# A two-direction gated scan and a 16-expert layer on one core: late scan, late gelus, and first logits from raw transposed x

## The chip, the core and the metric

One Trainium2 chip, one NeuronCore of it. The metric is device time of one execution in microseconds (us), the median of several runs. TensorE (PE) multiplies matrices, VectorE (DVE) does elementwise work, reductions and scans, ScalarE (ACT) applies functions, GpSimd (POOL) here issues the indirect transfers (scatters), SyncE (SP) issues plain transfers. Each engine runs its own list of instructions in order; they meet only at semaphores. ACT also issues transfers from its own queue.

## What is computed

`x` has 8 sequences of 256 tokens with 128 features (2048 tokens). Cut to what matters:

```python
xn = layernorm(x)
# attention part: two gated linear recurrences, one forward, one backward
xg = gelu(xn)                                  # tanh form
for direction in (fwd, bwd):
    p = xg @ Wx + bx
    a = sigmoid(p @ Wga + bga) * sigmoid(a_logit)
    xin = sqrt(1 - a * a) * (sigmoid(p @ Wgx + bgx) * p)
    h = linear_scan(a, xin)                    # along the 256 tokens
    out_direction = h @ Wo + bo
y = gelu((out_fwd + out_bwd) / 2 + xn) @ ld_W + ld_b + xn
# expert part: every token goes to its 2 best of 16 experts, 320 places each
logits = xn @ gate_w.T
z = for each expert e: gelu_exact(rows_e @ w1[e]) @ w2[e]   # 128 -> 256 -> 128
result = x + y + (z of both choices, weighted by their probabilities)
```

## The kernel before

Tokens lie in 16 tiles of 128 (`j`). They are loaded and normalised in five loads, `LOADS` = tiles 0-1, 2-3, 4-7, 8-11, 12-15. They are routed in four groups, `GROUPS` = tiles 0-1, 2-3, 4-7, 8-15. The recurrences work on four chunks of 512 tokens (`NC` = 4, `chunk(c)`), two sequences each.

**Front.** Per load, DVE takes statistics (`statistics`, `variances`), ACT the root (`root`), DVE the reciprocal (`deviations`, which also makes `shift` for ACT), and DVE or ACT the normalised rows (`normalise`). PE transposes them (`transpose_rows_in`), ACT copies the result to `xn_t` (`copy_out`), and PE multiplies `xn_t` by the gate weights (`logits`). DVE then clamps the logits at `SAT` = 17.5, takes the two largest with their numbers (`choose`), PE counts how many earlier tokens chose the same expert (`ranks`), and DVE turns that into a slot (`place`). Each choose, rank and place goes group by group. In between PE runs dummy products (`keep_warm`).

**Scatter.** POOL waits per group for `s_slot`, and per tile for `s_slots_empty[i]`: the five transfers that first fill the slot table with a mark (SP, `empty_slots`). It then scatters each tile's rows twice (2 choices) to `slot_rows`: 32 indirect transfers. When all have landed (`s_sent`), SP loads the experts' rows back (`xe`).

**Recurrences.** `projections(c)`, `gates(c, d)`, ACT's sigmoids and roots, DVE's `decays(c)`, then `scan(c)` (two multiplications and two scans, one per direction), then `outputs(c)` on PE on top of `twice_xn(c)` (2 xn), and ACT's gelu of half of that plus a bias into `xg_t` (line 554). All four chunks are done before the first expert product: PE waits `s_g` = 4 there. DVE then adds x and the normalised rows into `acc` (line 834, one instruction over 2048 columns).

**Experts.** Eight pairs of experts, five result tiles a pair. The first pair has its own code (`early_transposes`, `early_up`, `early_down`: lines 1075, 1084, 1101), the others `transpose_rows`, `up`, `down` (1039, 1049, 1064). ACT does their gelus, DVE copies results to `ye`, POOL scatters each tile to `choice_rows` (`return_tile`, line 396): 40 indirect transfers.

**Tail.** PE computes the last linear layer into four PSUM banks (lines 1153 to 1159, `LD`), then 24 and 8 dummy products with a wait for `s_back` ahead of each lot, then adds the weighted expert results of 8 of the 16 tiles through diagonal matrices (line 1176), which ACT copies and sends out. DVE does the other 8 tiles (lines 899, 903). SP and ACT load the expert results `back` once all returns have landed.

Of the kernel before, what the change touches and what calls it, by code (L numbers as in the profile page):

```python
# [6 lines left out]
def rglru_moe(nc, x_in, w_att, w_gate, cols_in, ldb_in, w1_in, w2_in, y_out):  # L7
# [11 lines left out]
    ALU = mybir.AluOpType  # L19
# [13 lines left out]
    LOADS = [(0, 2), (2, 4), (4, 8), (8, 12), (12, 16)]  # L33

# [41 lines left out]
    with ctx:  # L76
# [16 lines left out]
        wgate = sb("wgate", [P, E])  # L93
        cols = sb("cols", [P, 10])
# [44 lines left out]
        s_x = [sem(f"s_x{i}") for i in range(len(LOADS))]  # L139
        s_wts = sem("s_wts")  # L140
# [44 lines left out]
        s_o_ps = sem("s_o_ps")  # L185
        s_g = sem("s_g")
# [4 lines left out]
        s_xe_early = [sem(f"s_xe_early{i}") for i in range(3)]  # L191
# [37 lines left out]
        PROJ = [4, 5]  # L229
        ROUTE = [6, 7]  # L230
        OUT = [4, 5, 6, 7]
        NORM = [6, None, 2, 0]
        IN = [6, 6, 2, 0]

# [12 lines left out]
        LD = [0, 1, 2, 3]  # L247
# [20 lines left out]
        def _(sp):  # L268
# [10 lines left out]
            sp.dma_start(wgate[:], w_gate).then_inc(s_wgate, 16)  # L279
# [74 lines left out]
        def _(pool):  # L354
# [10 lines left out]
            nc.gpsimd.memset(ones[:], 1.0).then_inc(s_cst, 1)  # L365
            then_wait(nc.gpsimd.memset(before[:], 0.0))
# [61 lines left out]
        def _(act):  # L428
            for i in (1,):
                start, end = LOADS[i]  # L430
                act.dma_start(x[:, start:end, :], x_ap[:, start:end, :]).then_inc(s_x[i], 16)

# [37 lines left out]
            def normalise(i):  # L470

                act.wait_ge(s_shift, i)
# [6 lines left out]
            load_table(ACT.Sqrt)  # L479
            root(0)  # L480
            root(1)
            copy_out(0)
# [122 lines left out]
            expert(it, 3)  # L605

# [24 lines left out]
        def _(dve):  # L631
# [36 lines left out]
            def deviations(i):  # L668
# [4 lines left out]
                if 0 < i < 4:  # L673
                    nc.vector.scalar_tensor_tensor(shift[:, js], mv[:, js, 0], -1.0, rstd[:, js],
                                                   ALU.mult, ALU.mult).then_inc(s_shift, 1)
# [5 lines left out]
            def choose(g):  # L681
# [5 lines left out]
                then_wait(nc.vector.tensor_scalar(logit[:, js, :], logit_ps[g], SAT, None, ALU.min))  # L687
# [42 lines left out]
            dve.wait_ge(s_cst, 4)  # L730
            choose(0)
            variances(2)
            place(0)
            deviations(2)
            statistics(3)
            variances(3)
            choose(1)
            deviations(3)
            statistics(4)
            place(1)  # L740
# [26 lines left out]

            decays(0)
            place(3)
# [24 lines left out]

            scan(0)
            decays(2)
            decays(3)
            scan(1)
            scan(2)
            scan(3)  # L800
# [33 lines left out]
            nc.vector.tensor_tensor(acc[:], x[:], rows[:, :, 0:P], ALU.add).then_inc(s_base, 1)  # L834
# [10 lines left out]
            for i in range(SHARED):  # L845
                dve.wait_ge(s_xe_early[i], 32)
            dve.wait_ge(s_xe_early[SHARED], 48)
# [32 lines left out]
            results(it, 1)  # L880
            keep_tags(it, 1)
# [328 lines left out]
```

## Time and profile before

| | before |
|---|---|
| median of 3 runs | 135.43 us (134.13 to 138.11) |
| profiled execution, its own time | 135.0 us |
| its span in the trace | 133.2 us |
| PE busy | 118.0 us (89%) |
| POOL busy | 72.6 us (55%) |
| DVE busy | 73.2 us (55%) |
| ACT busy | 64.3 us (48%) |
| PE's share of the chain of work that ended last | 49% (DMA 13%, DVE 12%) |
| DMA share of the 16 engines in four stretches of 3.3 us, from 3.3 to 16.7 us | 1.02, 0.96, 1.05, 0.69 |

The span is what the trace covers; 1.8 us of the execution's own time lie around it. PE's busy share counts dummy products and pipelined ends. No engine's share tells what bounds the kernel, since the three stages have different limits; the timeline of each engine and the waits in it do.

### The profile page before, as it was taken

What the parts mean: (1) busy time and instruction counts of PE and PEld (TensorE: products, weight loads), DVE (VectorE), ACT (ScalarE), POOL (GpSimd) and SP (SyncE); (2) the same over time, 40 slices, a digit from 0 to 9 for tenths busy, and PEclk for the clock granted to TensorE, in tenths of its full rate; (3) what the DMA queues carried; (4) which work ended last, traced back from release to release, by engine and by line L of the source; (5) the groups of instructions that cost most, each with busy time, mean ns of one, the idle gap of its engine ahead of it and who ended that gap; (6) DMA issues with size and microseconds to landing.
All of it is one profiled execution on the core that took longest, in us unless ns stands there. A gap on an engine that the chain in (4) does not pass through costs nothing.

```text
span 133.2 us, 2103 instructions
## 1 busy us (share of the span) xinstructions
PE 118.0 (89%) x614; PEld 76.6 (57%) x614; DVE 73.2 (55%) x260; ACT 64.3 (48%) x117; POOL 72.6 (55%) x85
## 2 busy tenths in 40 slices
PE   2979997999599891986999999999999999999980
PEld 1344646454144340432986987979779777564670
DVE  6689980887908879999441514425144231210382
ACT  4155997774789989964514042240422493000021
POOL 5004778777877878000076478777787777860000
PEclk9999999999999999999999999999999999999999
DMA  3999659781111111125068848568483111114984
GB/s 66 367 291 378 255 208 387 195 284 60 42 62 40 60 40 62 29 70 118 7 144 226 239 96 244 169 173 231 146 261 125 36 52 35 52 35 90 378 321 158
DMA packets 17691, 20.75 MB, mean 156 GB/s; under 512 B 2799, under 2 KB 13298, under 8 KB 17682
## 3 DMA queue, kind: packets, MB, share of 16 engines
q1 hardware_dynamic: 9730, 10.52, 25.6%
q10 hardware_dynamic: 5648, 5.90, 14.2%
q0 software_dynamic: 2304, 4.23, 9.6%
q8 instruction: 4, 0.07, 0.2%
q14 instruction: 5, 0.04, 0.1%
HBM read 10.61 MB, written 10.56 MB: 159 GB/s over the span
## 4 chain that ended last, share of the span: by engine, by line
PE 49%; DMA 13%; DVE 12%; issue 9%; ACT 7%; POOL 5%; POOLq 1%; ACTq 1%; DVEq 0%
PE ps L1064 13%; PE ps L1049 8%; PE ps L946 8%; PE ps L937 6%; POOL choice_rows L396 5%; DMA back<-choice_rows 5%; DVE gate_x L792 4%; PE ps L956 3%; DMA w<-w_d 3%; PE ps L927 3%; DMA x<-x_d 2%; PE ps L1039 2%; PE ps L1084 2%; ACT L445 2%; PE ps L917 2%
## 5 line engine op out<-in xcount | busy, mean ns | idle before, releaser
L396 POOL DMA_INDIRECT choice_rows<-ye,tags x40 | 38.9, 972 | 26.9 <-DVE ye L851 13.1
L387 POOL DMA_INDIRECT slot_rows<-rows,slot x32 | 31.8, 993 | 18.6 <-issue 10.1
L565 ACT ACTIVATE hid<-ps 128x640 f32<-128x640 f32 x14 | 9.8, 703 | 28.5 <-PE ps L1049 28.5
L956 PE MATMUL ps<-ones 128*128 128x512 bf16 x72 | 19.8, 411 | 2.4 <-POOL expert_id L370 2.4
L1064 PE MATMUL ps<-w,hid 128*128 128x128 f32 x168 | 21.3, 278 | 0.3 <-DMA w<-w_d 0.3
L1064 PEld LDWEIGHTS ps<-w,hid 128*128 128x128 f32 x168 | 19.8, 192 | 2.8 <-ACT hid L565 1.5
L1049 PE MATMUL ps<-xe_t,w 128*128 128x320 f32 x56 | 16.4, 437 | 0.0
L946 PE MATMUL ps<-proj,watt 128*128 128x512 f32 x32 | 14.5, 595 | 0.6 <-DVE gate_x L758 0.6
L956 PEld LDWEIGHTS ps<-ones 128*128 128x128 bf16 x72 | 7.4, 107 | 10.0 <-issue 2.5
L1049 PEld LDWEIGHTS ps<-xe_t,w 128*128 128x128 f32 x56 | 10.1, 190 | 3.6 <-DVE xe_t L809 0.2
L819 DVE COPY ye<-ps 128x256 f32<-128x256 f32 (+1 forms) x14 | 6.8, 491 | 9.8 <-PE ps L1064 9.4
L946 PEld LDWEIGHTS ps<-proj,watt 128*128 128x128 f32 x32 | 6.0, 190 | 8.5 <-issue 8.3
L445 ACT ACT_TABLE_LOAD x8 | 10.3, 1283 | 1.3 <-PEq L1203 1.2
L625 ACT COPY acc<-ps 128x256 f32<-128x256 f32 x4 | 1.5, 372 | 18.1 <-PE ps L1176 18.1
L792 DVE TENSOR_TENSOR_SCAN gate_x<-decay,ps 128x512 f32<-128x512 f32 x8 | 9.3, 1200 | 0.0
L937 PE MATMUL ps<-xg_t,watt 128*128 128x512 f32 x16 | 7.8, 612 | 1.4 <-ACT proj L467 1.4
L809 DVE COPY xe_t<-ps 128x640 f32<-128x640 f32 x7 | 5.8, 824 | 3.5 <-PE ps L1039 3.4
L829 DVE SCALAR_TENSOR_TENSOR tags<-xe,second 128x5 int32<-128x5 int32 x8 | 1.3, 162 | 11.1 <-SPq L332 11.1
L512 ACT ACTIVATE ps<-ps,cols 128x512 f32<-128x512 f32 x8 | 5.3, 659 | 3.9 <-PE ps L946 3.9
L950 PE MATMUL ps<-xn_t,twice 128*128 128x512 f32 x8 | 4.0, 605 | 3.1 <-DVE gate_x L792 3.1
L758 DVE TENSOR_TENSOR gate_x<-ps,proj 128x512 f32<-128x512 f32 x8 | 5.5, 689 | 2.0 <-ACT ps L512 2.0
L891 DVE TENSOR_TENSOR acc<-acc,ps 128x256 f32<-128x256 f32 x4 | 1.7, 422 | 8.5 <-PE ps L1159 8.5
(105 smaller groups left out, 174.3 us busy)
## 6 DMA issues: line engine op xcount, KB each, us to landing
w<-w_d ACTq DMA_DIRECT2D x16, 256.0 KB, 3.5
slot_rows<-empty_rows SPq DMA_DIRECT2D x5, 520.0 KB, 6.7
choice_rows<-zeros SPq DMA_DIRECT2D x1, 2048.0 KB, 9.7
xe<-slot_rows SPq DMA_DIRECT2D x15, 97.5 KB, 2.5
back<-choice_rows SPq DMA_DIRECT2D x4, 256.0 KB, 5.7
back<-choice_rows ACTq DMA_DIRECT2D x4, 256.0 KB, 6.1
xe<-slot_rows SPq DMA_DIRECT2D x15, 65.0 KB, 2.5
x<-x_d SPq DMA_DIRECT2D x3, 256.0 KB, 5.9
```

The lines of the kernel that those rows point to most:

```text
L387: pool.indirect_dma_start(slot_rows, bass.IndirectOffsetOnAxis(slot[:, k, j:j + 1], 0), rows[:, j, 0:ROW], None, bounds_check=NSLOT - 1, o ...
L396: pool.indirect_dma_start(choice_rows, bass.IndirectOffsetOnAxis(tags[:, r, n:n + 1], 0), ye[:, r, n, :], None, bounds_check=last_id, oob_ ...
L445: nc.scalar.activation(unused[:, tables[0]:tables[0] + 1], consts[:, 1:2], func)
L565: nc.scalar.activation(hid[:, o, :, o * HALF:o * HALF + CAP], ps[:, HID[o]:HID[o] + FB, 0:CAP], ACT.Gelu).then_inc(s_gelu, 1)
L792: nc.vector.tensor_tensor_scan(gate_x[:, d, way], decay[:, d, way], ps[:, b + d, there], 0.0, ALU.mult, ALU.add).then_inc(s_h, 1)
L809: nc.vector.tensor_copy(xe_t[:, r, :], xet_ps).then_inc(s_xet, 1)
L819: nc.vector.tensor_copy(ye[:, r, tiles, :], bank(RES[o], n * P).rearrange("p (n d) -> p n d", d=P)).then_inc(s_y, 1)
L937: mm(bank(PROJ[d]), watt[:, W_X + d, :], xg_t[:, chunk(c)], start=True, stop=True).then_inc(s_pj_ps, 1)
L946: mm(bank(GATE[2 * d + n]), watt[:, w + d, :], proj[:, d, chunk(c)], start=True, stop=True).then_inc(s_gate_ps, 1)
L956: mm(bank(b), ones[:], ones[:].unsqueeze(1).to_broadcast([P, 4, P]), start=True, stop=True)
L1049: last = mm(ps[:, HID[o] + b, 0:CAP], w1[:, r, o, b * P:(b + 1) * P], xe_t[:, r, o * CAP:(o + 1) * CAP], start=True, stop=True)
L1064: last = mm(result_ps(tile), hid[:, o, b, n * P:(n + 1) * P], w2[:, r, o, b, :], start=(b == 0 and (o == 0 or n > 0)), stop=(b == FB - 1 a ...
```

## The change

1. A second copy of the first four tiles of x comes in already transposed (`x_t`, 2 transfers of 128 KB). The gate weights are loaded on ACT's queue, ahead of x load 1. POOL builds `centre` (identity minus 1/128). PE multiplies it with the gate weights, ACT copies the result (`wgate_c`): gate columns with their mean taken out. The logits of loads 0 and 1 are x_t times these columns, without normalised rows; DVE multiplies them by `rstd` in the clamp (one instruction per tile instead of one per group).
2. Load 0 is now normalised by ACT, not DVE. The orders of DVE, ACT and PE in the front are rewritten; `place(3)` comes ahead of `decays(0)`, `ranks(3)` inside `gates(0)`.
3. `scan(3)`, `twice_xn(3)` and `outputs(3)` go behind the experts: `scan(3)` on DVE in the last pair of experts, the products into PE's tail between its first and second block.
4. Chunks 0 to 2 leave PSUM by an Identity; their tanh gelus come in one lot in ACT's list after the last expert gelu, with a table load. The table load for the expert gelu now stands ahead of the three Identities.
5. The additions into `acc` are four instructions ahead of `scan(0)`. The first pair's rows come by four transfers instead of seven, and its semaphores are two.

```diff
@@ sync
             load_x(0)
-            sp.dma_start(wgate[:], w_gate).then_inc(s_wgate, 16)
+            sp.dma_start(x_t[:, LOADS[0][0] * P:LOADS[0][1] * P],
+                         xt_in[:, LOADS[0][0] * P:LOADS[0][1] * P]).then_inc(s_x_t[0], 16)
             load_x(2)
...
-            for g in range(2 * SHARED):
-                load_parts(0, 0, 0, g, g + 1, s_xe_early[g // 2])
-            load_parts(0, 0, 0, PARTS - 1, PARTS, s_xe_early[SHARED])
-            load_parts(0, 0, 1, 0, PARTS, s_xe_early[SHARED])
-            load_parts(0, 0, 1, 1, PARTS - 1, s_xe_early[SHARED])
+            for o in range(2):
+                for first in range(2):
+                    load_parts(0, 0, o, first, PARTS - first, s_xe_early[o])
@@ gpsimd
+            then_wait(nc.gpsimd.memset(centre[:], -1.0 / P))
+            nc.gpsimd.affine_select(out=centre[:], in_=centre[:], compare_op=ALU.not_equal, fill=1.0 - 1.0 / P, base=0,
+                                    pattern=[[-1, P]], channel_multiplier=1).then_inc(s_cst, 1)
@@ scalar
+            act.wait_ge(s_centred_ps, 1)
+            nc.scalar.copy(wgate_c[:], centred_ps).then_inc(s_centred, 1)
             root(0)
             root(1)
+            normalise(0)
             copy_out(0)
             normalise(1)
...
-            load_table(ACT.Gelu_apprx_tanh)
-            for c in range(NC):
+            load_table(ACT.Gelu)
+            for c in range(SOON):
 
                 act.wait_ge(s_o_ps, c + 1)
-                nc.scalar.activation(xg_t[:, chunk(c)], bank(OUT[c]), ACT.Gelu_apprx_tanh,
-                                     scale=0.5, bias=bo_half[:]).then_inc(s_g, 1)
-
-            load_table(ACT.Gelu)
+                nc.scalar.activation(xg_t[:, chunk(c)], bank(OUT[c]), ACT.Identity,
+                                     scale=0.5, bias=bo_half[:]).then_inc(s_raw, 1)
...
+            load_table(ACT.Gelu_apprx_tanh)
+            act.wait_ge(s_raw, SOON)
+            for c in range(SOON):
+                nc.scalar.activation(xg_t[:, chunk(c)], xg_t[:, chunk(c)], ACT.Gelu_apprx_tanh).then_inc(s_g, 1)
+            for c in range(SOON, NC):
+                act.wait_ge(s_o_ps, c + 1)
+                nc.scalar.activation(xg_t[:, chunk(c)], bank(OUT[c]), ACT.Gelu_apprx_tanh,
+                                     scale=0.5, bias=bo_half[:]).then_inc(s_g, 1)
@@ vector
+                if g < RAW:
+
+                    dve.wait_ge(s_rstd, g + 1)
+                    for j in range(js.start, js.stop):
+                        last = nc.vector.tensor_scalar(logit[:, j, :], logit_ps[g][:, j - js.start, :], rstd[:, j:j + 1],
+                                                       SAT, ALU.mult, ALU.min)
+                    then_wait(last)
...
             statistics(1)
             deviations(0)
-            for j in range(*LOADS[0]):
-                normalise(0, j)
+            dve.wait_ge(s_cst, 5)
+            choose(0)
             variances(1)
+            place(0)
             deviations(1)
             statistics(2)
...
+            dve.wait_ge(s_xet, NP + 1)
+            for c in range(SOON, NC):
+                scan(c)
             keep_tags(it, 1)
@@ tensor
             outputs(0)
-            pe.wait_ge(s_h, 4)
+            outputs(1)
             twice_xn(2)
-            twice_xn(3)
-            for c in range(1, NC):
-                outputs(c)
+            outputs(2)
...
-            pe.wait_ge(s_g, NC)
+            pe.wait_ge(s_raw, SOON)
...
+            for c in range(SOON, NC):
+                twice_xn(c)
             for c, n in enumerate(PE_PIECES):
                 start, end = PIECES[n]
+                pe.wait_ge(s_g, c + 1)
+                if c == 1:
+                    for late in range(SOON, NC):
+                        outputs(late)
```

DVE's list in the front, before, from the reciprocal of load 0 on (`rows` is the normalised rows; with `top` they hold the chosen numbers, `ps` is PSUM):

```order
L671 RECIPROCAL rstd<-std 128x2
L678 TENSOR_SCALAR rows<-x,mv,rstd 128x128 x2
L665 BN_AGGR mv<-stats 128x2 x2
L671 RECIPROCAL rstd<-std 128x2
L674 SCALAR_TENSOR_TENSOR shift<-mv,rstd 128x2
L659 BN_STATS stats<-x 128x6 x4
L687 TENSOR_SCALAR logit<-ps 128x32
L689 MAX top<-logit 128x8 x2
```

And the same place after the change:

```order
L699 RECIPROCAL rstd<-std 128x2
L702 SCALAR_TENSOR_TENSOR shift<-mv,rstd 128x2
L719 TENSOR_SCALAR logit<-ps,rstd 128x16 x2
L725 MAX top<-logit 128x8 x2
L729 MAX_INDEX rows<-top,logit 128x8 x2
L731 TENSOR_TENSOR chosen<-expert_id,rows 128x2x32
L736 TENSOR_TENSOR mask<-chosen 128x32
L693 BN_AGGR mv<-stats 128x2 x2
L745 TENSOR_TENSOR rank_k<-chosen,ps 128x2x32
```

Choosing group 0 moved ahead of the variances of load 1 and of the statistics of load 2, and the slots of group 0 directly behind those variances.

ACT's list at its start, before:

```order
L453 ACTIVATE std<-mv,consts 128x2 x2
L458 COPY xn_t<-ps 128x256
L475 ACTIVATE rows<-x,shift,rstd 128x128 x2
L458 COPY xn_t<-ps 128x256
L453 ACTIVATE std<-mv,consts 128x4
```

And after:

```order
L498 COPY wgate_c<-ps 128x16
L470 ACTIVATE std<-mv,consts 128x2 x2
L492 ACTIVATE rows<-x,shift,rstd 128x128 x2
L475 COPY xn_t<-ps 128x256
L492 ACTIVATE rows<-x,shift,rstd 128x128 x2
```

Both roots (`std`, loads 0 and 1) stand ahead of the normalised rows of load 0, which have come to ACT from DVE.

PE's list behind the last expert products (`w,hid`), after the change (before, the same blocks without the rows of 991, 1064 and 1066):

```order
L1106 MATMUL ps<-w,hid 128x128 x12
L991 MATMUL ps<-xn_t,twice 128x512
L1202 MATMUL ps<-ldb,one_row 128x512
L1204 MATMUL ps<-acc,ident 128x256
L1208 MATMUL ps<-watt,xg_t 128x128 x4
L1064 MATMUL ps<-gate_x,watt 128x512
L1066 MATMUL ps<-gate_x,watt 128x512
L1202 MATMUL ps<-ldb,one_row 128x512
```

Three products of 512 columns have come into this list, each in two passes; the 32 dummy products behind the four blocks are as they were.

## Rows read from the trace of the kernel before

**Rows 1.** The page, GB/s moved by the DMA engines in 40 slices of 3.33 us
```profile
GB/s 66 367 291 378 255 208 387 195 284 60 42 62 40 60 40 62 29 70 118 7 144 226 239 96 244 169 173 231 146 261 125 36 52 35 52 35 90 378 321 158
```

**Rows 2.** POOL's timeline: start us, us, engine, line, operation, operands, count, [idle before]
```profile
14.64 0.97 POOL L387 DMA_INDIRECT slot_rows<-rows,slot  x1 [0.67 <-issue]
...
52.44 0.97 POOL L387 DMA_INDIRECT slot_rows<-rows,slot  x1 [0.30 <-issue]
66.56 0.97 POOL L396 DMA_INDIRECT choice_rows<-ye,tags  x1 [13.15 <-DVE ye L851]
...
118.19 0.97 POOL L396 DMA_INDIRECT choice_rows<-ye,tags  x1 [0.30 <-issue]
```

**Rows 3.** SP's timeline at the fourth fill of the slot table
```profile
6.64 1.39 SPq L274 DMA_DIRECT2D slot_rows<-empty_rows  x1
```

**Rows 4.** The same transfer, asked by tile: issue to landing
```profile
DMA to landing us min/median/max: 7.2/7.2/7.2
```

**Rows 5.** DVE's timeline, front, scans and last pair of experts
```profile
7.99 0.19 DVE L687 TENSOR_SCALAR logit<-ps 128x32 f32<-128x32 f32 x1 [0.30 <-PE ps L927]
...
9.64 0.22 DVE L709 TENSOR_TENSOR rank_k<-chosen,ps 128x64 f32<-128x64 bf16 x1
...
10.41 0.16 DVE L718 SCALAR_TENSOR_TENSOR slot<-part,place_e 128x4 int32<-128x4 int32 x1
...
11.68 0.38 DVE L665 BATCH_NORM_AGGREGATE mv<-stats 128x2 f32<-128x6 f32 x4
...
13.43 0.16 DVE L674 SCALAR_TENSOR_TENSOR shift<-mv,rstd 128x4 f32<-128x4 f32 x1
13.52 0.86 DVE L659 BATCH_NORM_STATS2 stats<-x 128x6 f32<-128x128 f32 x4
...
40.53 0.69 DVE L788 TENSOR_TENSOR ps<-ps,gate_x 128x512 f32<-128x512 f32 x1 [3.54 <-issue]
...
56.94 0.69 DVE L788 TENSOR_TENSOR ps<-ps,gate_x 128x512 f32<-128x512 f32 x1
...
58.20 2.32 DVE L792 TENSOR_TENSOR_SCAN gate_x<-decay,ps 128x512 f32<-128x512 f32 x2
...
107.75 0.17 DVE L829 SCALAR_TENSOR_TENSOR tags<-xe,second 128x5 int32<-128x5 int32 x1 [3.39 <-SPq L332]
...
129.97 0.61 DVE L903 SCALAR_TENSOR_TENSOR acc<-back,weight,acc 128x128 f32<-128x128 f32 x2
```

**Rows 6.** PE's timeline: first products, handover to the experts, tail
```profile
2.37 3.17 PE L956 MATMUL ps<-ones 128*128 128x512 bf16 x7 [2.37 <-POOL expert_id L370]
...
7.21 0.67 PE L927 MATMUL ps<-wgate,xn_t 128*128 128x16 f32 x4
...
63.04 1.13 PE L1084 MATMUL ps<-xe_t,w 128*128 128x128 f32 x8 [1.13 <-DVE xe_t L840]
...
108.19 1.12 PE L1153 MATMUL ps<-ldb,one_row 1*128 1x512 f32 x2
...
118.38 7.07 PE L956 MATMUL ps<-ones 128*128 128x512 bf16 x32
125.28 2.00 PE L1176 MATMUL ps<-back,diag 128*128 128x128 f32 x16
```

**Rows 7.** ACT's timeline: front, last chunk's gelu, last copy
```profile
6.22 0.30 ACT L453 ACTIVATE std<-mv,consts 128x2 f32<-128x2 f32 x1 [1.03 <-DVE mv L665]
...
6.94 0.88 ACT L475 ACTIVATE rows<-x,shift,rstd 128x128 f32<-128x128 f32 x2
...
15.86 1.28 ACT L445 ACT_TABLE_LOAD   x1
...
21.29 0.58 ACT L458 COPY xn_t<-ps 128x512 f32<-128x512 f32 x1 [0.59 <-PE ps L917]
...
61.73 0.69 ACT L554 ACTIVATE xg_t<-ps,bo_half 128x512 f32<-128x512 f32 x1 [2.01 <-PE ps L1022]
...
130.15 0.37 ACT L625 COPY acc<-ps 128x256 f32<-128x256 f32 x1 [0.93 <-PE ps L1176]
```

More of the change, by code:

```diff
@@ L139, in rglru_moe @@
         s_x = [sem(f"s_x{i}") for i in range(len(LOADS))]
+        s_x_t = [sem(f"s_x_t{i}") for i in range(RAW)]
+        s_centred_ps = sem("s_centred_ps")
+        s_centred = sem("s_centred")
         s_wts = sem("s_wts")
@@ L190, in rglru_moe @@
         s_xe = [sem(f"s_xe{r}") for r in range(2)]
-        s_xe_early = [sem(f"s_xe_early{i}") for i in range(3)]
+        s_xe_early = [sem(f"s_xe_early{o}") for o in range(2)]
         s_xet_early_ps = sem("s_xet_early_ps")
@@ L431, in _ @@
                 act.dma_start(x[:, start:end, :], x_ap[:, start:end, :]).then_inc(s_x[i], 16)
+                act.dma_start(x_t[:, start * P:end * P], xt_in[:, start * P:end * P]).then_inc(s_x_t[i], 16)
             def load_w1(it, r):
@@ L766, in decays @@
                                                 ALU.mult).then_inc(s_sq, 1)
+            place(3)
             decays(0)
-            place(3)
             decays(1)
@@ L793, in scan @@
                                                  ALU.mult, ALU.add).then_inc(s_h, 1)
+            for c in range(NC):
+                js = slice(c * TC, (c + 1) * TC)
+                nc.vector.tensor_tensor(acc[:, js, :], x[:, js, :], rows[:, js, 0:P], ALU.add).then_inc(s_base, 1)
             scan(0)
@@ L797, in _ @@
             decays(3)
-            scan(1)
-            scan(2)
-            scan(3)
+            for c in range(1, SOON):
+                scan(c)
             dve.sem_inc(s_xet, 1)
@@ L844, in _ @@
                     ins.then_inc(s_xet, 1)
-            for i in range(SHARED):
-                dve.wait_ge(s_xe_early[i], 32)
-            dve.wait_ge(s_xe_early[SHARED], 48)
+            for o in range(2):
+                dve.wait_ge(s_xe_early[o], 32)
             keep_tags(0, 0)
@@ L880, in _ @@
             results(it, 1)
+            dve.wait_ge(s_xet, NP + 1)
+            for c in range(SOON, NC):
+                scan(c)
             keep_tags(it, 1)
@@ L924, in logits @@
                     pe.wait_ge(s_slot, g - 1)
-                pe.wait_ge(s_xnt, i + 1)
+                if i < RAW:
+                    pe.wait_ge(s_x_t[i], 16)
+                    pe.wait_ge(s_centred, 1)
+                else:
+                    pe.wait_ge(s_xnt, i + 1)
                 for j in range(*LOADS[i]):
-                    last = mm(logit_ps[g][:, j - start, :], xn_t[:, j * P:(j + 1) * P], wgate[:], start=True, stop=True,
-                              skip_group_check=True)
+                    last = mm(logit_ps[g][:, j - start, :], (x_t if i < RAW else xn_t)[:, j * P:(j + 1) * P],
+                              (wgate_c if i < RAW else wgate)[:], start=True, stop=True, skip_group_check=True)
                 if LOADS[i][1] == end:
@@ L971, in ranks @@
                 last.then_inc(s_rank, 1)
-            pe.wait_ge(s_cst, 4)
-            keep_warm(PROJ[0], 7)
-            transpose_rows_in(0)
+            pe.wait_ge(s_cst, 5)
+            keep_warm(PROJ[0], 3)
             pe.wait_ge(s_wgate, 16)
+            mm(centred_ps, centre[:], wgate[:], start=True, stop=True).then_inc(s_centred_ps, 1)
             keep_warm(PROJ[0], 2)
             logits(0)
+            logits(1)
+            keep_warm(PROJ[0], 1)
+            transpose_rows_in(0)
+            ranks(0)
+            keep_warm(PROJ[0], 2)
             transpose_rows_in(1)
-            keep_warm(PROJ[0], 1)
-            ranks(0)
-            logits(1)
             keep_warm(PROJ[0], 5)
+            ranks(1)
+            keep_warm(PROJ[0], 2)
             transpose_rows_in(2, 2)
-            ranks(1)
             keep_warm(PROJ[0], 2)
@@ L999, in _ @@
             gates(0, 0)
+            ranks(3)
             gates(0, 1)
-            ranks(3)
             projections(2)
```

46 lines of the change are left out of this document (26 added, 20 removed).

## The prediction

> **What bounds the kernel now.** I read the chain's shares first, where PE leads with about half, and then each engine's timeline, because the chain changes hands. The reader is to see three stages.
>
> Up to about 61 us the work goes through front, gates and scans: DVE's last scan ends at 60.52 (58.20 + 2.32) [rows 5], ACT starts on PE's last output product at 61.73 and ends its gelu at 62.42, and the first expert product starts at 63.04 [rows 6, 7]. The other arm, POOL's 32 scatters, ends at 53.41 [rows 2]; it has time to spare.
>
> From the first return at 66.56 to the last, issued at 118.19, POOL makes 40 in 51.63 us, 1.32 us each [rows 2]. PE starts its tail at 108.19, 10 us ahead of POOL's last return [rows 6]. So POOL sets the end, and it is shifted by what the first expert product is shifted by.
>
> In the tail PE works without a pause: four blocks from 108.19 to 118.38 (10.19), 32 dummy products in 6.90, then the weighted sums from 125.28 [rows 6]. That row carries no wait: the data came just before. DVE's last addition ends at 130.58 [rows 5] and ACT's last copy at 130.52 [rows 7], with the same sort of output transfer behind them. So any delay of the sums on PE, beyond nothing, delays the end.
>
> **The change, part by part.**
>
> *First logits.* Before, DVE starts choosing group 0 at 7.99 and the slots are done at 10.57 [rows 5]. After, PE starts later, since it waits for one more constant: POOL's two added instructions are an estimated 0.6 us (between nothing and 0.9; no row shows them alone), so 2.97. Three dummy products at 0.43 each (the first seven start within 3.17 minus the tail of the last, 0.2 [rows 6]), 0.25 for the centred columns, two dummies 0.85, and two tiles of logits 0.67 [rows 6] give 5.4 + 0.67 = 6.1. ACT's small copy lies beside the two dummies. The transposed x, issued at the place of the gate weights, should be there by 5. So choosing starts 1.9 us earlier.
>
> But the gain is lost at once. DVE chooses until 7.5 (9.28 - 7.99 = 1.3, plus 0.1 for the second clamp; I place the end where rows 5 show the rank product at 9.64, less 0.3 for four variances [rows 5]). Only then come `variances(1)` (0.25), and ACT has `root(1)` queued ahead of the rows of load 0: 0.30 and 0.88 [rows 7], until 9.0. Transposes and rank products take 0.6, and DVE stands meanwhile, with every later statistic behind it. Slots start at 9.65 and take 0.93 (9.64 to 10.57 [rows 5]): **slots of group 0 at 10.6, as before.**
>
> *What that does to POOL.* Nothing good: the third scatter starts at 14.64, and it was held by the fourth fill of the slot table, issued at 6.64 and landed 7.2 later, at 13.8 [rows 2 to 4]. The added 256 KB share these engines; bounds are nothing and 0.7 us (256 KB at the 378 GB/s of the front's busiest slice [rows 1]), I take 0.4. 53.41 becomes 53.8, far ahead of need. The Trainium skill ("DMA: Bandwidth & Descriptors", Issuing engines are not separate DMA queues) says that transfers from SP, ACT and POOL end on the same 16 engines and interleave; by it moving the gate weights to ACT's queue buys no bandwidth, and the 0.7 is the term to take. Neither value reaches the sum.
>
> *DVE, ACT and PE in the front.* Before, load 3's `shift` is ready at 13.59 [rows 5], 3.0 us behind the first slots. After, between these two also stand: statistics of loads 2 and 4 (0.86 each), variances of load 2 (0.3), its deviations (0.3), the slots of group 1 (0.93), a clamp (0.1) and a wait for ranks(1) (0.1): 3.45. So shift(3) comes at 17.05. ACT goes straight from there through rows and root to its table load: 15.86 [rows 7] becomes 19.0, 3.1 later. PE recovers some: with the transposes of load 4 ahead of `logits(3)`, its wait for ACT's last copy (0.6, the copy at 21.29 [rows 7]) lies behind other work. I take **2.3 us** for the gates and all behind them, with bounds 0.5 (all but the table's own slip absorbed) and 3.4 (nothing recovered). From there on PE is full, so nothing gives it back. `place(3)` ahead of `decays(0)` costs nothing: DVE waits 3.5 us ahead of `scan(0)` at 40.53 [rows 5]. The same hole takes the four additions, 2.3 us.
>
> *Handover.* One scan less is 3.58 us (56.94 to 60.52 [rows 5]). Scan(2) ends at 56.94 + 2.3 = 59.2. Behind it ACT can start 1.2 later (61.73 after 60.52 [rows 5, 7]), ACT's Identity takes what the gelu took, 0.7, and with 0.2 for semaphores and weights (an estimate; 0.04 to 0.3 stand between such steps) the first expert product starts at 61.4. Against 63.04 that is **1.65 us earlier**, and POOL's whole chain with it. ACT's table for the experts is loaded while PE still computes.
>
> *Tail.* PE gets 3 products in two passes of 0.43, thus 2.6 us, between 108.19 and the dummies, whose number stays. `scan(3)` on DVE (3.6) starts at about 104.0 and its end at 107.6 meets the wait for tags at 107.75 [rows 5]: free, and if that cover were gone POOL would still not need the result for 5 us. ACT's gelus (a table load 1.28 and four times 0.6) end ahead of PE's blocks. But the sums start 2.6 later. Before, they were spread to 130.1 by the data's arrival; after, all data are there, and 32 products at 0.12 take 3.9: 125.28 + 2.6 + 3.9 = 131.8, ACT's last copy ends at 132.2 instead of 130.52. Against DVE's 130.58 the end is **1.65 us later** (bounds: nothing and 2.6).
>
> On the table load the Trainium skill ("ScalarE: Activation LUTs", What ACT_TABLE_LOAD costs) gives about 2.66 us with a drain. By that, ACT's first late gelu would end 1.4 us later and PE's first block would wait some 0.5. The row has 1.28, and the sum goes by it.
>
> **Sum.** 135.0 (the profiled execution) - 1.65 + 1.65 = 135.0. That execution is 0.4 under the median of the runs shown; I say 135.1.
>
> **The rivals.**
>
> *A. The front does not slip.* If the shift is about 0.5 at the gates, the first expert product comes 3.5 us earlier: 135.0 - 3.5 + 1.65 = 133.2, and with no slip at all 132.7. For it: before, ACT has short waits in the front. Against: DVE had no wait between 7.99 and its slots of group 1.
>
> *B. The tail's products are free.* If the data come later than PE's dummies, 135.0 - 1.65 = 133.4. Against: the 7.07 us row is followed at once by the sums.
>
> *C. PE's clock rises late; slower.* The first seven dummies went at 0.43 each, the 32 in the tail at 0.216 [rows 6]: the lower of its two levels, 1.2 GHz, against 2.4. Before, PE was busy from 2.37 nearly throughout until then. After, it starts later and stands from about 7.0 to 8.6 and again to 11.5. If the lower level holds until ranks(2), the five dummies ahead of ranks(1) cost 1.1 more, transposes and logits 0.9: 137.0. It turns slower by over 2% where the level still holds at `projections(1)`, since PE is full from there on and each us costs another half: 138.1 and up. Beside this, the Trainium skill ("TensorE: Matmul & The Clock Gate", What's actually happening) says that the default state is throttled and that activity releases it; by that rule a front with holes is where this would happen.
>
> *D. The scatters become the bound.* They need a slip of over 2 us at the slot fills or at group 2's slots, which come at 21.5 where POOL wants them at 22. Then about 136.
>
> **How the numbers follow.** Forecast (both terms within 1 us) 0.55, A 0.17, B 0.10, C 0.12, D 0.06. The range 132.6 to 137.4 takes in A, B, most of D and the first half of C. Faster by over 2% is under 132.7: the far half of A, or A with B, 0.13. Slower by over 2% is over 138.1: the far half of C and a little of D, 0.09. The rest, 0.78, is within 2%, about what a measurement of this kernel can tell from no change.
>
> **What would show it.** Slots of group 0 at 10.6 and DVE idle for about 1.9 us ahead of the rank product; the third scatter at 14.6 to 15.3; ACT's gelu table load near 19; the first expert product near 61.4; POOL's last return issued near 116.5; PE's blocks, with the late products among them, over about 12.8 us; ACT's last copy some 1.6 us behind DVE's last addition. A load table near 16, or a wait of PE ahead of its sums, would make it wrong to the fast side, dummies at 0.43 behind 12 us to the slow side.

## The result and the profile after

| | before | after |
|---|---|---|
| median of 4 runs each | 135.06 us (134.13 to 138.11) | 136.84 us (136.68 to 137.60) |
| profiled execution, its span | 135.0, 133.2 us | 136.78, 135.0 us |
| PE's share of the chain that ended last | 49% | 74% |
| scans ahead of the experts end | 60.52 | 60.20 |
| first expert product | 63.04 | 62.82 |
| POOL's last return issued | 118.19 | 118.06 |
| ACT's last copy, DVE's last addition end | 130.52, 130.58 | 132.16, 130.20 |

Ratio 1.020, 95% interval 1.014 to 1.026: **the change makes the kernel 1.8 us slower**. That it is slower is clear of the noise; whether by more than 2% is not. The forecast was no change, 135.1. Some executions of this program are slower as a whole, whatever the kernel, and the ratios here and below leave them out on both sides.

The page of the kernel after: PE's granted clock in 40 slices of 3.4 us, and the shares of the chain.

```profile
PEclk9999999999999999869999999999999999999999
...
PE 74%; ACT 8%; DMA 7%; DVE 4%; issue 3%; POOL 1%; ACTq 0%; POOLq 0%; DVEq 0%
```

PE's share rose from 49% to 74% because the last stretch of the chain is now PE alone; before, it went through POOL's last return and the loads behind it.

DVE's timeline, the lines that answer to [rows 5]: start, us, engine, line, operands, in brackets the idle time ahead.

```profile
6.27 0.38 DVE L719 TENSOR_SCALAR logit<-ps,rstd 128x16 f32<-128x16 f32 x2 [0.17 <-PE ps L968]
...
7.75 0.24 DVE L693 BATCH_NORM_AGGREGATE mv<-stats 128x2 f32<-128x6 f32 x2
9.72 0.22 DVE L745 TENSOR_TENSOR rank_k<-chosen,ps 128x64 f32<-128x64 bf16 x1 [1.73 <-PE ps L1010]
...
10.50 0.17 DVE L754 SCALAR_TENSOR_TENSOR slot<-part,place_e 128x4 int32<-128x4 int32 x1
...
14.67 0.22 DVE L745 TENSOR_TENSOR rank_k<-chosen,ps 128x64 f32<-128x64 bf16 x1 [0.81 <-PE ps L1010]
...
17.69 0.16 DVE L702 SCALAR_TENSOR_TENSOR shift<-mv,rstd 128x4 f32<-128x4 f32 x1
...
57.88 2.32 DVE L826 TENSOR_TENSOR_SCAN gate_x<-decay,ps 128x512 f32<-128x512 f32 x2
...
129.59 0.61 DVE L940 SCALAR_TENSOR_TENSOR acc<-back,weight,acc 128x128 f32<-128x128 f32 x2
```

The reader sees the forecast's chain: choosing begins 1.7 us earlier, DVE then stands 1.73 us for ACT's root and rows, and the slots of group 0 are done at 10.67, where they were at 10.57. What the forecast did not have is the size of the wait ahead of 14.67: it had 0.1 there, and it is 0.81.

ACT's timeline, the answers to [rows 7]:

```profile
19.74 1.28 ACT L462 ACT_TABLE_LOAD   x1
...
24.48 0.58 ACT L475 COPY xn_t<-ps 128x512 f32<-128x512 f32 x1
...
106.49 1.28 ACT L462 ACT_TABLE_LOAD   x1
107.79 0.20 ACT L462 ACTIVATE unused<-consts 128x1 f32<-128x1 f32 x1
107.89 1.65 ACT L629 ACTIVATE xg_t<-xg_t 128x512 f32<-128x512 f32 x3
...
131.79 0.37 ACT L653 COPY acc<-ps 128x256 f32<-128x256 f32 x1 [0.52 <-PE ps L1224]
```

The table load has slipped by 3.88 (15.86 before), the copy of `xn_t` by 3.19 (21.29 before). The late gelus start 1.4 us behind the start of their table load.

PE's timeline, the answers to [rows 6]:

```profile
2.95 1.46 PE L997 MATMUL ps<-ones 128*128 128x512 bf16 x3 [2.95 <-POOL expert_id L385]
...
8.76 0.86 PE L954 MATMUL ps<-ident,rows 128*128 128x128 f32 x2 [0.97 <-ACT rows L492]
...
11.52 0.86 PE L954 MATMUL ps<-ident,rows 128*128 128x128 f32 x2 [0.97 <-ACT rows L492]
12.17 2.34 PE L997 MATMUL ps<-ones 128*128 128x512 bf16 x5
...
16.10 0.59 PE L997 MATMUL ps<-ones 128*128 128x512 bf16 x2
...
55.65 1.21 PE L1064 MATMUL ps<-gate_x,watt 128*128 128x512 f32 x2 [1.97 <-DVE gate_x L826]
56.76 2.07 PE L1066 MATMUL ps<-gate_x,watt 128*128 128x512 f32 x2
58.63 1.70 PE L991 MATMUL ps<-xn_t,twice 128*128 128x512 f32 x2
60.16 1.02 PE L1064 MATMUL ps<-gate_x,watt 128*128 128x512 f32 x2
...
62.82 1.16 PE L1126 MATMUL ps<-xe_t,w 128*128 128x128 f32 x8 [0.56 <-ACT xg_t L574]
...
89.29 1.57 PE L1106 MATMUL ps<-w,hid 128*128 128x128 f32 x12 [0.73 <-DMA w<-w_d]
...
108.25 1.02 PE L991 MATMUL ps<-xn_t,twice 128*128 128x512 f32 x2
...
121.11 7.07 PE L997 MATMUL ps<-ones 128*128 128x512 bf16 x32
128.02 3.73 PE L1224 MATMUL ps<-back,diag 128*128 128x128 f32 x32
```

And one line of the kernel before:

```profile
9.90 1.24 PE L956 MATMUL ps<-ones 128*128 128x512 bf16 x5
```

Three things stand here. The five dummies at 12.17 take 2.34 us, 0.43 each as in [rows 6] at the start; in the kernel before the same five took 1.24. So PE works at the lower of its levels (1.2 GHz, not 2.4) until about 15.5, where before it had left it by about 8. At 55.65 to 60 it falls back for a while: `outputs(1)` and `twice_xn(2)` take 2.07 and 1.70 where 1.02 to 1.12 is usual. And from 108.25 PE runs without a pause to the last sum, which is 2.0 us too late for DVE's side.

### The profile page after: what moved, and what is told of

It reads as the page before. It is cut to its first block, busy times and chain, and to the rows that moved or that the text cites. A ratio compares the mean times of both kernels' runs of the same rounds, so it can differ in the third digit from the quotient of the medians.

```text
span 135.0 us, 2125 instructions
## 1 busy us (share of the span) xinstructions
PE 121.0 (90%) x616; PEld 78.5 (58%) x616; DVE 73.4 (54%) x264; ACT 66.9 (50%) x123; POOL 74.2 (55%) x87
## 4 chain that ended last, share of the span: by engine, by line
PE 74%; ACT 8%; DMA 7%; DVE 4%; issue 3%; POOL 1%; ACTq 0%; POOLq 0%; DVEq 0%
PE ps L1106 12%; PE ps L997 11%; PE ps L1091 8%; PE ps L987 8%; DMA w<-w_d 7%; PE ps L978 5%; PE ps L1202 3%; PE ps L1066 3%; PE ps L1224 3%; PE ps L968 3%; PE ps L1208 3%; PE ps L954 2%; PE ps L1126 2%; PE ps L1064 2%; PE ps L1081 2%
## 5 line engine op out<-in xcount | busy, mean ns | idle before, releaser
L402 POOL DMA_INDIRECT slot_rows<-rows,slot x32 | 32.7, 1022 | 19.0 <-DVE slot L754 10.1
L997 PE MATMUL ps<-ones 128*128 128x512 bf16 x72 | 21.4, 430 | 2.9 <-POOL expert_id L385 2.9
L954 PE MATMUL ps<-ident,rows 128*128 128x128 f32 x16 | 4.7, 334 | 1.9 <-ACT rows L492 1.9
L1064 PE MATMUL ps<-gate_x,watt 128*128 128x512 f32 x8 | 4.3, 616 | 2.0 <-DVE gate_x L826 2.0
L532 ACT ACTIVATE decay<-ps,cols 128x512 f32<-128x512 f32 x8 | 5.5, 687 | 1.0 <-PE ps L987 1.0
```

The source lines that it names most:

```text
L402: pool.indirect_dma_start(slot_rows, bass.IndirectOffsetOnAxis(slot[:, k, j:j + 1], 0), rows[:, j, 0:ROW], None, bounds_check=NSLOT - 1, o ...
L532: nc.scalar.activation(dst, bank(GATE[2 * d + n]), ACT.Sigmoid, bias=cols[:, b + d:b + d + 1]).then_inc(s_gate, 1)
L954: last = nc.tensor.transpose(xnt_bank(i)[:, n * P:(n + 1) * P], rows[:, start + n, 0:P], ident[:])
L997: mm(bank(b), ones[:], ones[:].unsqueeze(1).to_broadcast([P, 4, P]), start=True, stop=True)
```

## The experiments

Twelve runs. The first column after the time (a median) is the ratio to the kernel before, run beside it on the same chip, with its 95% interval. The chips are not the same for all rows, so the ratios compare two rows better than their times do. The other columns are read from the timelines of one profiled execution each, in us of the span. "Tail begins" is PE's first product behind the last expert product.

| kernel | time | ratio | first expert product | tail begins | ACT's last copy | DVE's last addition |
|---|---|---|---|---|---|---|
| after | 136.84 | 1.020 (1.014, 1.026) | 62.82 | 108.25 | 132.16 | 130.20 |
| e1 fewer tail dummies | 135.2 | 0.999 (0.994, 1.005) | 63.72 | 108.76 | 130.59 | 130.63 |
| e2 late part only | 133.17 | 0.984 (0.975, 0.993) | 59.68 | 104.15 | 128.06 | 126.47 |
| e12 the same again | 135.51 | 0.994 (0.986, 1.001) | 62.66 | 106.94 | 130.85 | 129.17 |
| e3 front part only | 139.75 | 1.034 (1.023, 1.045) | 66.95 | 112.66 | 134.53 | 134.70 |
| e4 variances first | 135.48 | 0.999 (0.992, 1.005) | 61.78 | 106.77 | 130.68 | 129.32 |
| e7 two dummies, not five | 136.75 | 1.016 (1.009, 1.023) | 62.69 | 108.18 | 132.09 | 129.72 |
| e9 holes filled | 135.87 | 1.002 (0.997, 1.008) | 62.53 | 107.29 | 131.20 | 129.66 |
| e5 dummies ahead of `outputs(1)` | 137.48 | 1.021 (1.012, 1.029) | 62.87 | 108.68 | 132.59 | 130.36 |
| e6 e2 with e1's tail | 133.91 | 0.995 (0.987, 1.003) | 61.44 | 107.55 | 128.87 | 128.59 |
| e11 e6 with e5's dummies | 133.39 | 131.16 to 135.07 in four runs, no ratio | 59.12 | 104.40 | 126.24 | 126.43 |
| e8 e4, e5, e7 and e1 together | 133.68 | 0.992 (0.983, 1.001) | 60.62 | 106.01 | 127.63 | 127.69 |
| e10 e4, e9, e5 and e1 together | 133.12 | 0.982 (0.974, 0.991) | 60.81 | 105.37 | 128.00 | 127.86 |

### The tail: e1

From the kernel after:

```diff
-            keep_warm(HID[1] + 1, 24)
+            keep_warm(HID[1] + 1, 12)
```

> The changed kernel with 20 instead of 32 dummy products ahead of the last weighted sums on PE; 12 x 0.216 us is the 2.6 us that the late products added. Theory (PE's tail sets the end): the sums start near 125.4 instead of 128.02, ACT's last copy falls from 132.16 to about 130.3, level with DVE's last addition at 130.20, and the kernel takes 1.6 to 1.9 us less, about 135.0 us. Rival (POOL's returns and the loads behind them set the end, PE only follows): no change, 136.8 us, with PE waiting for data where the dummies were.

Measured 135.2, so 1.6 us less than the kernel after. ACT's last copy and DVE's last addition now end level, at 130.59 and 130.63, although the experts began 0.9 us later in this execution. In all seven profiled executions with the late products and all 32 dummies (after, e2, e4, e5, e7, e9, e12), ACT's last copy ends 23.91 us behind the beginning of PE's tail, to the hundredth. So with 32 dummies nothing but PE's arrival at its tail sets the time; DVE's last addition, which waits for POOL's returns, ends 1.4 to 2.4 us ahead of that copy. With 20 it is 21.83 in e1, and the data set the end again. The tail's term of the forecast, 1.65, is confirmed in sign, place and size.

### One half at a time: e2, e12, e3

e2 is the kernel before with the change's points 3 to 5 (late scan, products and gelus, Identity, four additions, the first pair's loads); e3 has points 1 and 2 alone. Their cores:

```diff
 e2 (front as before)
-            pe.wait_ge(s_g, NC)
+            pe.wait_ge(s_raw, SOON)
 e3 (recurrences and tail as before)
+            choose(0)
             variances(1)
+            place(0)
```

> The kernel before with only the late part of the change (scan 3, its output products and the gelus behind the experts, the four additions, the four transfers for the first pair); its front is that of before. Theory (the front slip ate the early end of the scans, the tail gives 1.65 back): first expert product near 59.3 instead of 63.04 or 62.82, POOL's first return near 63, end 3.7 - 1.65 = 2.1 us under before, about 133.0 us (0.985 of before). Rival (the late work itself costs: DVE's scan in the last pair holds tags and returns, or scatters now bind the handover): first expert product at 60.5 or later, or gaps between POOL's last returns, and 134.5 us or more.

> The kernel before with only the front part of the change (transposed x, centred columns, the new orders of DVE, ACT and PE). Theory: everything behind the gates slips by 3.2 us as in the changed kernel, nothing gives it back, first expert product near 66.2, about 138.3 us (1.023 of before). Rival (the slip is absorbed by waits between gates and experts): first expert product near 64, 136 us or less.

e2 comes out at 133.17, a gain of 1.6%; e3 at 139.75, a loss of 3.4% and 1.4 us more than expected: its scans end 3.9 us behind those of the kernel before, not 3.2, and its expert stage takes 45.71 us from the first product to the tail, not 45.15. The late half does what the forecast priced: the first expert product comes 3.4 us earlier (one scan less is 3.58) and the tail gives 1.6 back. PE's timeline of e2:

```profile
52.16 1.12 PE L1031 MATMUL ps<-gate_x,watt 128*128 128x512 f32 x2 [1.97 <-DVE gate_x L800]
53.27 1.13 PE L1033 MATMUL ps<-gate_x,watt 128*128 128x512 f32 x2
...
58.87 0.44 PE L1084 MATMUL ps<-ident,xe 128*128 128x128 f32 x2 [0.98 <-DMA xe<-slot_rows]
59.68 1.13 PE L1093 MATMUL ps<-xe_t,w 128*128 128x128 f32 x8 [0.37 <-DVE xe_t L849]
...
117.01 7.07 PE L967 MATMUL ps<-ones 128*128 128x512 bf16 x32
```

The same wait of 1.97 us stands ahead of the same product as in the kernel after, and the two products behind it keep their 1.12: the wait alone does not bring the fall of the clock. A second wait is new: at 58.87 PE stands 0.98 us for the experts' rows, which SP can load only behind POOL's last scatter. ACT's last Identity ended at 58.62, so without that wait the first expert product would come about 1.0 us earlier (an estimate: in the kernel after it starts 0.05 behind the end of that Identity). With the old front the scatters are close to binding; in e11 below, whose last scatter is issued 0.8 us earlier (52.60 after 53.40), the rows are there in time.

e12, the same kernel on another chip, is a warning.

> The late part of the change alone once more, on the same chip as the two versions beside it, to compare them: 133.2 as before, first expert product at 59.7, ACT's last copy 1.8 us behind DVE's last addition.

Measured 135.51 and a first expert product 3 us later; the interval of its ratio takes in 1. PE's timeline of e12 and its windows (columns: stretch, its length, busy us of PE, PE's loads, DVE, ACT and POOL, granted clock, DMA share, GB/s):

```profile
10.54 2.29 PE L967 MATMUL ps<-ones 128*128 128x512 bf16 x5
...
24.88 3.55 PE L948 MATMUL ps<-xg_t,watt 128*128 128x512 f32 x4
```

```profile
8.00:14.60 6.60, 6.19 (x22) 3.17 (x22) 5.92 (x43) 2.51 (x7) 2.19 (x3) 1.00 1.00 359
...
24.00:31.00 7.00, 7.00 (x19) 3.67 (x20) 3.51 (x30) 4.47 (x8) 5.48 (x6) 0.76 0.34 100
```

With the front untouched, PE stayed at its lower level until about 14.6 (about 8 in e2), and it fell again at 24 to 31, where the products of `projections(1)` took 3.55 us (1.96 in the kernel before). So both the late rise and the later fall can come without the new front. Of the five profiled executions with the old front the rise came by about 8 in four and at 14.6 in one; of the seven with the new front and unfilled holes it came at 14 to 17.5 in all. A median of this kernel hangs on that, and e2's gain is 0.6 to 1.6% by the two comparisons.

### The front: e4, e7, e9

e4, from the kernel after, on DVE:

```diff
             deviations(0)
+            variances(1)
             dve.wait_ge(s_cst, 5)
             choose(0)
-            variances(1)
```

> The changed kernel with one line moved: DVE takes the variances of load 1 ahead of choosing group 0 instead of behind it. Theory (ACT's second root, queued ahead of the rows of load 0, waits for those variances, and DVE then stands 1.7 us ahead of the rank product): rank product of group 0 at about 8.3 instead of 9.72, ACT's gelu table load at 18.3 instead of 19.74, about 135.4 us. Rival (the slip comes from DVE's longer list and the slow first products on PE, not from that wait): table load at 19.2 or later, 136.5 us or more.

135.48, 1.4 us less. The wait ahead of the first rank product falls from 1.73 to 0.48, as ACT's root of load 1 no longer waits for the choosing:

```profile
8.84 0.22 DVE L745 TENSOR_TENSOR rank_k<-chosen,ps 128x64 f32<-128x64 bf16 x1 [0.48 <-PE ps L1010]
```

The table load comes 0.9 earlier, though the first logits were 0.5 later here. The forecast's reason why the early choosing gains nothing is shown.

e7, from the kernel after, on PE ahead of `ranks(1)`:

```diff
-            keep_warm(PROJ[0], 5)
+            keep_warm(PROJ[0], 2)
             ranks(1)
```

> The changed kernel with 2 instead of 5 dummy products ahead of the rank products of group 1. Theory (with PE still at its lower clock these five took 2.34 us instead of 1.24 and held the rank products, DVE stood 0.81 us for them): rank product of group 1 on DVE near 13.9 instead of 14.67, ACT's gelu table load near 19.0 instead of 19.74, 0.8 us less, about 136.0 us. Rival (fewer dummies only put off the rise of PE's clock and the later products pay it back): table load at 19.6 or later, 136.8 us or more.

136.75, no gain. DVE's wait of 0.81 is gone and `shift` of load 3 comes 0.7 earlier (17.00), but PE then stays slow for longer: the transposes of load 2 with their dummies run at the lower level until about 17.5, not 15.5, and the table load comes later than in the kernel after (20.27). That the fewer dummies put off the rise is not shown: e5, whose front is that of the kernel after, rose at about 17 too, and e8 and e4, which differ in the front by just these three dummies, both at about 14.3.

e9 does the opposite: it fills PE's two waits of 0.97 us.

```diff
             logits(1)
-            keep_warm(PROJ[0], 1)
+            keep_warm(PROJ[0], 3)
             transpose_rows_in(0)
             ranks(0)
-            keep_warm(PROJ[0], 2)
+            keep_warm(PROJ[0], 4)
             transpose_rows_in(1)
```

> The kernel after, with two dummy products more in each of its two early holes on TensorE: ahead of the transposes of load 0 (one becomes three, the wait of 0.97 us ahead of 8.76) and behind ranks(0) (two become four, the wait of 0.97 ahead of 11.52). The dummies end about when the awaited rows come. Theory 1, that TensorE's late rise to its higher level (15.5 us after, about 7.6 us before) comes from its being idle in these holes: the five dummies ahead of ranks(1), 2.34 us in the kernel after, go in 1.2 to 1.5; DVE's wait of 0.81 ahead of its rank product of group 1 goes; ACT's table load comes at about 18.5 instead of 19.74, the first expert product at about 61.7 instead of 62.8, time 135.7 against 136.8. Rival, that the start which is 0.6 us later and other things set the clock: the five dummies still take 2.34, and time is 136.8 to 137.2 (the added dummies can only be in the way).

135.87, 1.0 us less with four products more. PE's timeline of e9:

```profile
9.25 0.86 PE L954 MATMUL ps<-ident,rows 128*128 128x128 f32 x2 [0.23 <-ACT rows L492]
...
10.03 1.86 PE L997 MATMUL ps<-ones 128*128 128x512 bf16 x4
12.01 0.71 PE L954 MATMUL ps<-ident,rows 128*128 128x128 f32 x2
12.56 1.24 PE L997 MATMUL ps<-ones 128*128 128x512 bf16 x5
```

The five dummies take 1.24 again, and DVE's wait of 0.81 is gone. From the first logits to `shift` of load 3, DVE needs 10.62 us (6.77 to 17.39) where the kernel after needs 11.42 (6.27 to 17.69), e1, e3 and e5 11.40 to 11.43: exactly 0.8. That the low level cost DVE some 0.8 us is shown twice, as the wait goes with fewer dummies (e7) and with faster ones (e9). That the holes kept the level low is borne out but not settled: with both filled it ended at about 12.2 in e9 and 12.5 in e10, with one or both open at 14 to 17.5 in seven executions; but each kernel was profiled once, and e2 and e12, the same kernel, lie 6.6 us apart. The gain at the table load was less than expected (0.26, not 1.2), because the first logits came 0.5 later in this execution (0.8 less 0.5). Of the 1.0 us, 0.3 came by the first expert product and 0.7 between it and the tail, where e9 waits 0.21 for `w` and the kernel after 0.73. So only the 0.3 belong to the front.

### The fall at 55 us: e5, e6, e11

e5, from the kernel after:

```diff
             outputs(0)
+            pe.wait_ge(s_gate, 4 * NC)
+            keep_warm(GATE[1], 8)
             outputs(1)
```

> The changed kernel with 8 dummy products on PE in its wait ahead of the output products of chunk 1 (PE stands there from 53.7 to 55.65, and products that take 0.43 each elsewhere took up to twice that from 55.65 to 60.2). Theory (PE's clock fell to its lower level behind that wait and the slow products delay the handover by 0.8 us): products at 0.43 throughout, first expert product near 62.0 instead of 62.82, about 136.0 us. Rival (the clock falls with the long pattern of work before it, not with that wait, since the kernel with the late part alone has the same wait of 1.97 us and no fall): slow products again, 136.8 us.

137.48: **no gain**. The fall is gone in this execution, but the rise in the front came still later (about 17), which took the table load to 20.45. What the fall costs is read over many runs better than in this one: from ACT's table load in the front to the first expert product there are 42.42 us in the four profiled executions without the fall (e5, e7, e8, e10), and 42.94 to 43.19 in the four with it (after, e1, e4, e9). So it costs 0.5 to 0.8. That these dummies prevent it is not shown. In the four executions that have them (e5, e8, e10, e11) there is no fall here; of the eight that have this wait without them, five fall (after, e1, e4, e6, e9) and three do not (e2, e7, e12).

e6 is e2 with e1's edit of the tail, e11 is e6 with e5's dummies.

> The late part of the change alone, with 20 instead of 32 dummy products ahead of the last weighted sums. Theory: the two terms add up, handover 3.4 us earlier as with 32 dummies (first expert product at 59.7), sums at 121.4 instead of 123.9, ACT's last copy level with DVE's last addition, 1.6 us less than the 133.2 of the late part with 32: 131.5 us (0.972 of before). Rival (fewer dummies let PE's clock fall ahead of the sums, or the data come later than 121.4): 132.5 us or more.

> The late part of the change alone (late scan, products and gelus), with 12 instead of 24 dummies in the tail and eight dummies in the wait ahead of outputs(1). Theory: the tail edit is worth 1.6 us as it was on the kernel after, and the same edit on the late part alone gave only -0.3 to +0.7 because TensorE's clock fell in it before the experts; with the clock held by the dummies the first expert product is at 59.7 and the time is 133.2 - 1.6 = 131.6. Rival, that the late part alone gains nothing from a shorter tail because the last transfers set the end: 133.2, with ACT's last copy still level with DVE's last addition.

e6 missed its 131.5 by 2.4 us. The tail edit worked there (last copy and last addition 0.3 apart, 1.6 in e2), but PE's granted clock fell twice ahead of the experts:

```profile
PEclk9999999689999999769999999999999999999999
```

e11's profiled execution took 131.16, the shortest of the study, with no fall and the last copy and addition level; two of its four took 134.8 and 135.1 at a lower mean clock. The mechanism expected for it is there when the clock holds; that the dummies hold it is not shown, and with this spread nothing follows from the median.

### All mends together: e8, e10

e8 is the kernel after with the edits of e4, e7, e5 and e1; e10 has e9's edit in place of e7's:

```diff
 e10, against e8
-            keep_warm(PROJ[0], 1)
+            keep_warm(PROJ[0], 3)
...
-            keep_warm(PROJ[0], 2)
+            keep_warm(PROJ[0], 4)
             transpose_rows_in(1)
-            keep_warm(PROJ[0], 2)
+            keep_warm(PROJ[0], 5)
             ranks(1)
```

> The changed kernel with all four edits at once: variances of load 1 first, 2 dummies ahead of the rank products of group 1, 8 dummies in the wait ahead of the output products of chunk 1, and 20 instead of 32 in the tail. Theory: the parts add up: 135.5 (variances first) less 1.6 (tail) less 0.6 (ranks) less 0.5 to 0.8 (clock), about 132.6 us, still behind the late part alone with fewer dummies, since about 1 us of the slip stays. Rival (the front is then no longer a loss): 131.5 us or less.

> The kernel after with everything together: variances(1) ahead of choose(0) on DVE, the two early holes on TensorE filled with two dummies each, eight dummies in the wait ahead of outputs(1), and 12 instead of 24 dummies ahead of the second wait in the tail. If the lower clock in the front is what is left of the slip: table load of ACT at about 17.5, first expert product at about 60.3, last return at about 115.5, ACT's last copy level with DVE's last addition at about 127.2, time 132.5. Rival, that the rise of the clock does not hang on the holes: table load about 18.8, time 133.5 to 134.2, as with fewer dummies instead of more.

133.68 (expected 132.6) and 133.12. e10 beats both kernels: ratio 0.982 (0.974 to 0.991), 3.7 us below the kernel after in median. Its table load came at 18.39, not at the expected 17.5, and its first expert product at 60.81, not at 60.3. DVE's timeline of e10 shows why:

```profile
9.15 0.22 DVE L745 TENSOR_TENSOR rank_k<-chosen,ps 128x64 f32<-128x64 bf16 x1 [1.32 <-PE ps L1010]
```

This wait is 0.51 in e8. With the variances first, ACT's rows of load 0 are done at 7.28, and the three dummies that fill the first hole hold PE until 8.41. From the first logits to `shift` of load 3 e10 needs 10.07 us and e4 10.01: what the filling gives at the second wait (0.81 in e4, gone here) it costs at the first (0.48 in e4). e8, with fewer dummies and none added, needs 9.27. e10's end stands level: ACT's last copy at 128.00, DVE's last addition at 127.86. e8's interval ends at 1.001, and between e8 and e10 nothing is shown.

Nor does e10 show a gain of the new front. Its counterpart with the old one is e11, on the same chip, with the same late part, tail and gap dummies: 133.39 in median, 131.16 at best where e10 has 132.7, and a first expert product at 59.12, 1.7 us ahead of e10's.

## Why the prediction was wrong

The sign was missed: forecast 135.1, no change beyond 2%; measured 136.84, slower by 1.4 to 2.6%. The time lies inside the range, near where the rival C (the clock rises late) put it with the lower level holding until `ranks(2)`, 137.0, at a chance of 0.12. The level was gone at about 15.5, earlier than that; the fall at 55 to 60 and the expert stage, which C did not have, made up the rest. So it is luck that the sum of C fits. The forecast's own sign for the slow side, dummies at 0.43 behind 12 us, was there (12.17).

**Right.** Slots of group 0 at 10.67 (forecast 10.6), and why: undoing the order (e4) gives the time back. Choosing from 6.27 (6.1). Third scatter at 14.43, just ahead of the 14.6 to 15.3 forecast; the added 256 KB cost nothing that shows there. (DVE waits 1.30 us for x at 5.36, where it took those statistics at 4.78 before; which of the moved transfers does it is not shown.) The additions and `place(3)` hidden. PE's recovery of 0.8 between table load and gates: 0.69 (3.88 to 3.19). The tail: ACT's last copy ends 1.96 behind DVE's last addition (1.65), and e1 gives 1.6 back.

**Wrong: the handover, "1.65 us earlier".** It measured 0.22 (63.04 to 62.82). Inside it the step that failed is "I take 2.3 us for the gates and all behind them": it measured 3.19, near the upper bound of 3.4. The forecast had `shift` of load 3 at 17.05, with 0.1 for the wait for ranks(1); it came at 17.85, and the wait was 0.81. The forecast priced that wait, and PE's whole front, with the clock of the kernel before, though it had itself named the holes in PE's new front. In e9, with the holes filled, the wait goes and 0.8 us with it. The slip keeps its size up to the scans (3.18, 57.88 after 54.70), which end at 60.20 instead of 59.24; 0.08 of this is the forecast's base, 56.94, the start of what follows on the scan, whose row ends at 57.02. Behind it the first product came 2.62 later, not 2.2: the fall at 55 to 60 costs 0.5 to 0.8 there, and without it the estimate would have been a little high. Together 0.96 + 0.42 = 1.4 at the first expert product (the forecast's own terms behind the scan, 1.2, 0.7 and 0.2, add up to 2.1; it used 2.2).

The Trainium skill ("TensorE: Matmul & The Clock Gate", What's actually happening) says that the throttled state is the default and that activity releases it. The traces agree as far as they go: the lower level ended at 12.2 and 12.5 with the holes filled, at 14 to 17.5 with one or both open (two and seven executions). The forecast named the rule and gave it 0.12.

**Missing: the expert stage.** The forecast shifted PE's tail with the first expert product. It takes 45.43 us between them, 45.15 before: 0.28 more. Its length goes with PE's waits for expert weights (`w`) in it: 44.28 to 44.56 in the three executions with none (e2, e10, e12), 45.15 with one of 0.30 (before), 45.43 with one of 0.73 (after, at 89.29), 45.81 with 1.20 in two (e5). Why they come in one execution and not in another is not shown. With 32 dummies each of these tenths goes straight into the time.

**The account.** At the end: 1.4 (first expert product) + 0.28 (expert stage) - 0.09 (tail, 23.91 from its beginning to the last copy, where the forecast had 24.0), and 0.2 from the last copy to the end of the span (2.84, 2.62 behind the later of the two before): 1.8, the difference between 136.78 and the 135.0 of the sum.

**Rivals.** A (no slip) fell: the slip was 3.2. B (the late products are free) fell by e1. D (scatters bind) fell for this kernel, although group 2's slots, done at 22.72 where the forecast had 21.5, do hold POOL for 1.5 us where before it had none:

```profile
23.51 1.07 POOL L402 DMA_INDIRECT slot_rows<-rows,slot  x1 [1.76 <-DVE slot L754]
```

The last scatter is issued at 53.92; SP asks for the first rows from 56.6 on, they land about 2.5 later, and PE takes them at 61.88, so some 2 us are to spare (an estimate). In e2, whose experts begin 3.1 us earlier, they do bind. On the late table load the page's figure of the Trainium skill ("ScalarE: Activation LUTs", What ACT_TABLE_LOAD costs), 2.66, is not what this trace has: the gelus begin 1.40 us behind the start of a load of 1.28.

**Open.** Why the clock falls at 24 to 31 or at 55 to 61 in some executions and not in others of the same kernel, why e12 rose late with the old front, and why expert weights come late in some executions.

## What to carry to other kernels

A change to a front that is kept fast by dummy products is also a change to the clock. Recount the holes and the dummies together, and price every product behind a new hole at the lower level until the trace shows otherwise: here moving logits 1.7 us ahead opened two holes of 0.97 us, and with the lower level that followed DVE lost 0.8 us. A dummy is right only in a hole that is there: in e10, where one line of order had closed the first hole, its fillers made DVE wait 0.8 us longer. Work moved into a tail is free only if its dummies are cut by as much: 12 fewer gave back all of the 1.6 us. And work that one engine can start early pays nothing while its next instruction waits for another engine whose input was moved behind it; here one line of order was worth about 1.4 us.

## What the runs showed of the hardware that was not expected

- In the front the page's granted clock does not show the lower level: it reads 1.00 for 8.0 to 14.6 us of e12 while the dummies take 0.43 to 0.46 each (0.216 in the tail). The falls later do show in it, 0.72 for 55 to 61 us of the kernel after, 0.76 above. In the first 20 us the level has to be read from the durations.
- The same kernel rose from the lower level by about 8 us in one execution and at 14.6 in another (e2, e12), and ACT's table load came 2.2 us later, of which 0.5 stood already at DVE's first logits.
- A wait of 1.97 us ahead of the same product was followed by a fall in the kernel after, e1, e4, e6 and e9, and by none in e2 and e7, nor in e12 (2.03).
- With four dummies added in PE's two early waits the lower level ended at 12.2 and 12.5 (e9, e10), without them at 14 to 17.5 (seven executions, in two of which one of the waits was gone already). Without three of the five dummies at 12 us it ended at 17.5 once (e7) and at 14.4 once (e8).
